# Two chained cross-attentions on eight cores: fp32 tails, packed inputs, whole values, finer waits, new orders and banks

### Which function is being tuned?

```python
# first layer, one head of width 256; left = x, right = ctx (154 rows)
q, k, v = left @ Wq, right @ Wk, right @ Wv
x = softmax(q @ k.T * 256 ** -0.5) @ v + left
# second layer, 16 heads of width 64; Q = x, K = V = ctx
Qh, Kh, Vh = (Q @ W_Q), (K @ W_K), (V @ W_V)          # reshaped to (B, H, rows, 64)
scores = Qh @ Kh.T / 8 + triu(full(-1e9), k=1)        # causal mask, 154 keys
out = (softmax(scores) @ Vh).reshape(...) @ W_O
x = Q + out
return (x - mean(x)) * rsqrt(var(x) + 1e-5) * ln_gamma + ln_beta
```

### Which lines change?

The host lays all inputs but gamma and beta into one array, piece after piece in the order of loading, each contiguous by partition, with context and first key weights together and x in two halves. The values of the second layer are computed from whole fp32 weights and context, so their high and low parts are gone. The tail values and tail probabilities are kept whole in fp32, one 32-row block for each head, and the tail product is a plain fp32 matmul of 32 rows by 64 columns for each head, in place of two fp32r matmuls of 128 rows for each pair. The turned probabilities are written in blocks of 32 columns. Low parts of wq, and most of wo, move from GpSimd to VectorE. Every item has a semaphore count of its own, waits stand between the matmuls of a product, projections go tile by tile, and banks and the orders of all engines are new. ScalarE's first wq part stands behind the first layer's exponentials. The last group is split into tiles 0, 1 and tiles 2, 3.

```diff
 # SyncE: loads
-            sp.dma_start(wk0_s[:, :, :], by_rows(wk0)).then_inc(wk0_in, 16)
-            sp.wait_ge(ctx_blank, 1)
-            sp.dma_start(ctx[:, :, 0:J], by_rows(ctxT)).then_inc(ctx_in, 16)
-            sp.dma_start(wq0_s[:, :, :], by_rows(wq0T)).then_inc(wq0_in, 16)
-            sp.dma_start(wv0_s[:, :, :], by_rows(wv0)).then_inc(wv0_in, 16)
-            sp.dma_start(x_cols[:, :, :], xT_v).then_inc(xT_in, 16)
...
+PACKED = (("first", KD * D + KD * JZ), ("wq0", KD * D), ("x0", KD * N // 2), ("x1", KD * N // 2), ("wv0", KD * D),
+          ("wk0h", KD * HALF), ("wq0h", KD * HALF), ("wk1h", KD * HALF), ("wv0h", KD * HALF), ("wv1h", KD * HALF),
+          ("mask", J), ("wq1h", KD * HALF), ("wo0h", PAIRS // 2 * D), ("wo1h", PAIRS // 2 * D))
...
+            for name, n in PACKED:
+                src = packed[at:at + P * n].rearrange("(p n) -> p n", p=P)
...
+                sp.dma_start(into[name], src).then_inc(loaded[name], 16)
+                at += P * n
 # orders, the beginning
     "tensor": """
-        warm, keys0, values0_main, mix, values0_tail, scores0 0, scores0 1, scores0 2, scores0 3, keys 0,
-        turn0 0, turn0 1, turn0 2, turn0 3, keys 1, keys 2, y 0, y 1, values_tail, keys 3, queries 0,
+        warm, keys0 0, keys0 1, mix 0, mix 1, scores0 3, scores0 0, scores0 2, scores0 1, values0_main,
+        values0_tail, turn0 0, turn0 1, turn0 2, turn0 3, keys 1, keys 0, y 0, y 1, keys 2, values 0, queries 0,
...
     "scalar": """
-        keys0_out, ctx_hi, wq_hi 0, values0_hi, exp0 0, exp0 1, exp0 2, exp0 3, keys_hi 0, wv_hi 0, turn0_hi,
-        keys_hi 1, keys_hi 2, wv_hi 1, wv_hi 2, y_hi 0, y_hi 1, wo_hi 0, wq_hi 1, wo_hi 1, keys_hi 3,
+        keys0_out 0, keys0_out 1, mix_out 0, mix_out 1, exp0 0, exp0 3, exp0 2, exp0 1, values0_main_hi,
+        values0_tail_hi, turn0_main_hi, wq_hi 0, turn0_tail_hi, turn0_tail_again, keys_hi 1, y_hi 0, wq_hi 1,
...
 # TensorE: values of the second layer
             def values(h):
-                pe.wait_ge(ctx_lo, 1)
-                pe.wait_ge(wv_lo, 2 * (h + 1))
+                pe.wait_ge(loaded[f"wv{h}h"], 16)
                 free_bank("values", h)
-                product(bank_of("values", h)[:, :], [tuple(c[:, k, :] for c in ctx_s) for k in range(KD)],
-                        [tuple(w[:, k, h * HALF:(h + 1) * HALF] for w in wv_parts) for k in range(KD)])\
-                    .then_inc(values_ready, 1)
+                whole(bank_of("values", h)[:, :], lambda k: ctx[:, k, 0:JM], lambda k: wv_s[:, h, k, :])\
+                    .then_inc(made["values"], 1)
 # TensorE: attend
-            def attend_tail(dst, g, pair, cols):
-                pe.matmul(dst, v_tail_hi2[pair][:, g, :], pt_tail[pair][:, cols], start=True, stop=False,
-                          skip_group_check=True)
-                pe.matmul(dst, v_tail_rest[pair][:, g, :], pt_tail[pair][:, cols], start=False, stop=False,
-                          skip_group_check=True)
...
+            def attend(g, r):
...
+                def turned(part, h):
+                    return pt[part, g % 2, :, tiles, h, :].rearrange("p b t n -> p t b n")
+
+                for h in range(HG):
+                    part, a = slice(h * TR, (h + 1) * TR), h % 2
+                    pe.matmul(rows[h // 2][pair_rows(a), 0:n], v_tail[part, g, :], turned(part, HG),
+                              start=True, stop=False, skip_group_check=True)
...
+                for h in range(HG):
+                    cols = slice((HG * g + h) * DK, (HG * g + h + 1) * DK)
+                    last = pe.matmul(rows[h // 2][pair_rows(h % 2), 0:n], v_main[:, cols], turned(slice(0, P), h),
+                                     start=False, stop=True, skip_group_check=True)
+                last.then_inc(made["attend"], 1)
 # ScalarE and VectorE: tail probabilities
-                for pair in range(2):
-                    r = pair_rows(pair)
-                    copy(pt_tail[pair][r, cols], bank_of(*user)[r, cols]).then_inc(tail_hi, 1)
...
-                    lo(pt_tail[pair][pair_rows(1 - pair), cols], bank_of(*user)[r, cols], pt_tail[pair][r, cols])\
-                        .then_inc(tail_lo, 1)
...
+                copy(pt[:, g % 2, :, tiles, HG, :],
+                     bank_of("tail", g, r)[:, 0:(tiles.stop - tiles.start) * P]
+                     .rearrange("p (t b n) -> p b t n", b=BLOCKS, n=TR)).then_inc(made["tail_out"], 1)
 # TensorE: waits inside a product (queries; scores and project likewise)
-                product(bank_of("queries", p)[:, :], [tuple(w[:, k, cols] for w in wq_s) for k in range(KD)],
-                        [tuple(y[:, k, :] for y in yT_s) for k in range(KD)]).then_inc(queries_ready, 1)
+                pe.wait_ge(*done("wq_hi", p // 2))
+                for k in range(KD):
+                    pe.wait_ge(*done("y_hi", k))
+                    pe.matmul(rows, wq_s[0][:, f, k, cols], yT_s[0][:, k, :], start=k == 0, stop=False)
+                pe.wait_ge(*done("wq_lo", p // 2))
+                for k in range(KD):
+                    pe.matmul(rows, wq_s[1][:, f, k, cols], yT_s[0][:, k, :], start=False, stop=False)
+                for k in range(KD):
+                    pe.wait_ge(*done("y_lo", k))
+                    last = pe.matmul(rows, wq_s[0][:, f, k, cols], yT_s[1][:, k, :], start=False, stop=k == KD - 1)
```

More of the change, by code:

```diff
@@ L28 @@
 HALF = 512
+BLOCKS = P // TR
 EPS = 1e-5
@@ L53 @@
[L53 to L57, removed]
@@ new lines @@
+        warm, keys0 0, keys0 1, mix 0, mix 1, scores0 3, scores0 0, scores0 2, scores0 1, values0_main,
+        values0_tail, turn0 0, turn0 1, turn0 2, turn0 3, keys 1, keys 0, y 0, y 1, keys 2, values 0, queries 0,
+        queries 1, scores 0 0, queries 2, scores 1 0, scores 2 0, scores 0 1, scores 1 1, scores 3 0, queries 3,
+        scores 2 1, values 1, keys 3, values_tail, turn 0, turn 1, scores 4 0, scores 3 1, scores 5 0,
+        scores 4 1, queries 5, queries 4, scores 6 0, scores 5 1, scores 6 1, turn 2, turn 3, scores 7 0,
@@ new lines, in listed, with places @@
+def listed(items):
+    return [(item.split()[0], *map(int, item.split()[1:])) for item in items.split(",")]
+ORDERS = {engine: listed(items) for engine, items in ORDERS.items()}
+BANK_USERS = [listed(users) for users in BANK_USERS]
+BANK_OF = {user: n for n, users in enumerate(BANK_USERS) for user in users}
+def places():
+    place = {}
+    for engine, items in ORDERS.items():
+        counts = {}
+        for item in items:
+            counts[item[0]] = counts.get(item[0], 0) + 1
+            place[item] = (engine, counts[item[0]])
+    return place
@@ L132, in bank_before, with range_of, sums_place, takers @@
     return users[at - 1] if at else None
-def cross_attention(nc, xT, ctxT, causal, wq0T, wk0, wv0, wq, wk, wv, wo, gamma, beta, out):
+def range_of(g, t):
+    return next(r for r, tiles in enumerate(RANGES[g]) if t in range(*tiles))
+def sums_place(t):
+    return next((n, tiles.index(t)) for n, tiles in enumerate(SUMS) if t in tiles)
+def takers(user):
+    kind, at = user[0], user[1:]
+    return {
+        "warm": lambda: (), "fill": lambda n: (),
+        "keys0": lambda m: (("keys0_out", m),), "mix": lambda m: (("mix_out", m),),
+        "values0_main": lambda: (("values0_main_lo",),), "values0_tail": lambda: (("values0_tail_lo",),),
+        "scores0": lambda t: (("exp0", t),),
+        "turn0_main": lambda: (("turn0_main_lo",),),
+        "turn0_tail": lambda: (("turn0_tail_lo",),),
+        "y": lambda m: (("y_add", m),),
+        "keys": lambda g: (("keys_lo", g),), "values": lambda h: (("values_out", h),),
+        "values_tail": lambda: (("values_tail_out",),), "queries": lambda p: (("queries_lo", p),),
+        "scores": lambda s, pair: (("exp", s, pair),),
+        "turn": lambda s: (("turned_out", s),), "tail": lambda g, r: (("tail_out", g, r),),
+        "attend": lambda g, r, pair: (("attend_lo", g, r, pair),),
+        "acc": lambda n: tuple(("centre", t) for t in SUMS[n]),
+    }[kind](*at)
+def readers_before(g):
+    if g == 0:
+        return tuple(("keys", other) for other in range(G))
+    if g == 1:
+        return ("values", 0), ("values", 1), ("values_tail",)
+    return (("attend", g - 2, len(RANGES[g - 2]) - 1),)
+def cross_attention(nc, packed, gamma, beta, out):
     es = ExitStack()
@@ L146, in split, with from_early @@
             return sb(name + "_hi", shape, F32R), sb(name + "_lo", shape, F32R)
[L149 to L154, removed]
+        blocks = sb("blocks", [P, 2, BLOCKS, NT, HG + 1, TR])
+        early = blocks[:, :].rearrange("p g b t h n -> p (g b t h n)")
+        def from_early(at, k, n):
+            return early[:, at:at + k * n].rearrange("p (k n) -> p k n", k=k)
+        wq0_s, wv0_s = (from_early(n * KD * D, KD, D) for n in range(2))
+        keys0, mix = (from_early(KD * (2 * D + n * J), KD, J) for n in range(2))
+        probs0 = from_early(KD * (2 * D + 2 * J), NT, JZ)
+        first = sb("first", [P, KD * (D + JZ)])
```

(85 more changed lines are left out.)

1004 lines of the change are left out of this document (498 added, 506 removed), and 3 rows, old and new, of the table FIRST_BANKS.

### What did one profiled run look like?

How to read it: one execution, slowest core, us unless ns; L and a number is a source line. 1 busy time by engine, 2 the same in 40 slices (tenths; PEclk the granted TensorE clock), 3 DMA queues, 4 the chain that set the end, 5 groups by cost and what they waited for, 6 DMA issues and landing times.

```text
span 99.4 us, 1643 instructions; the slowest of 8 cores (96.3 to 99.4 us)
## 1 busy us (share of the span) xinstructions
PE 86.2 (87%) x526; PEld 67.7 (68%) x526; DVE 59.8 (60%) x143; ACT 66.2 (67%) x213; POOL 48.1 (48%) x62
## 2 busy tenths in 40 slices
PE   5972999498769999999989999999999999999800
PEld 5952959195547977878965589855999649795800
DVE  1000013698956869659794978766777718358581
ACT  5020004899796998989899989967999788371100
POOL 5999000066950145968613994684055582503030
PEclk9999589999999999999999999999999999999998
DMA  1989899995100000000000000000000000000113
GB/s 26 225 133 337 162 242 364 385 309 187 53 0 0 3 3 0 0 0 7 0 0 0 0 0 0 0 7 3 0 3 0 0 0 0 7 0 0 49 56 106
DMA packets 5064, 6.63 MB, mean 67 GB/s; under 512 B 320, under 2 KB 3264, under 8 KB 5056
## 3 DMA queue, kind: packets, MB, share of 16 engines
q1 hardware_dynamic: 5056, 6.53, 22.9%
HBM read 6.00 MB, written 0.52 MB: 66 GB/s over the span
## 4 chain that ended last, share of the span: by engine, by line
PE 61%; DMA 13%; ACT 10%; issue 5%; DVE 4%; SPq 3%; POOLq 1%; DVEq 0%; POOL 0%
PE scores L789 14%; DMA wq_raw<-wq_dram 13%; PE acc L789 12%; PE job L789 9%; PE turned_main L936 8%; PE job L966 6%; PE job L996 2%; PE job L947 2%; PE job L949 2%; ACT pt_tail L406 2%; DVE keys_lo L637 2%; PE turned_main L789 2%; ACT keys_hi L406 2%; ACT v_tail_hi L406 1%; ACT exps L503 1%
## 5 line engine op out<-in xcount | busy, mean ns | idle before, releaser
L354 POOL TENSOR_TENSOR probs<-exps,inv_sums 128x512 f32<-128x512 f32 (+1 forms) x32 | 21.7, 702 | 20.9 <-DVE inv_sums L670 20.8
L503 ACT ACTIVATE exps<-scores,neg_max 128x154 f32<-128x154 f32 x64 | 24.2, 390 | 2.9 <-DVE neg_max L664 1.7
L664 DVE TENSOR_REDUCE neg_max<-scores 128x2 f32<-128x308 f32 x32 | 15.1, 476 | 6.8 <-PE scores L789 6.2
L360 POOL TENSOR_TENSOR cT_lo<-pt_main,cT_hi 128x512 fp32r<-128x512 f32 x4 | 5.1, 1277 | 16.6 <-ACT cT_hi L406 16.6
L503 ACT ACTIVATION_READ_ACCUMULATOR exps<-scores,neg_max 128x1 f32 x64 | 13.0, 204 | 0.0
L789 PE MATMUL scores<-keys_hi,qT_hi 128*128 128x308 f32 x32 | 11.6, 363 | 0.8 <-ACT exps L503 0.6
L789 PEld LDWEIGHTS scores<-keys_hi,qT_hi 128*128 128x128 f32 x32 | 6.1, 190 | 6.1 <-issue 3.4
L936 PE MATMUL turned_main<-ident,probs 128*128 128x128 f32 x64 | 9.8, 276 | 0.2 <-ACT pt_main L406 0.2
L789 PE MATMUL scores<-keys_lo,qT_hi 128*128 128x308 f32 x32 | 9.7, 304 | 0.0
L789 PE MATMUL scores<-keys_hi,qT_lo 128*128 128x308 f32 x32 | 9.7, 303 | 0.0
L936 PEld LDWEIGHTS turned_main<-ident,probs 128*128 128x128 f32 x64 | 7.4, 140 | 2.8 <-issue 2.0
(11 more groups left out here) (136 smaller groups left out, 214.2 us busy)
## 6 DMA issues: line engine op xcount, KB each, us to landing
pt_main<-wk_dram SPq DMA_DIRECT2D x2, 512.0 KB, 11.0
wq_raw<-wq_dram SPq DMA_DIRECT2D x2, 512.0 KB, 13.4
pt_main<-wv_dram SPq DMA_DIRECT2D x2, 512.0 KB, 12.4
wo_raw<-wo_dram SPq DMA_DIRECT2D x2, 512.0 KB, 13.5
x_cols<-xT_dram SPq DMA_DIRECT2D x1, 512.0 KB, 7.9
out_dram<-yT SPq DMA_DIRECT2D x4, 128.0 KB, 1.8
wk_s<-wk_dram SPq DMA_DIRECT2D x1, 256.0 KB, 3.2
wq_s<-wq0T_dram SPq DMA_DIRECT2D x1, 256.0 KB, 6.9
```

Of the source, the lines that this page charges most:

```text
L354: last = pool.tensor_tensor(dst, exps[:, s % RING, :, first:first + width], inv_sums[:, t, :].unsqueeze(2).broadcast_to([P, HG, width]), A ...
L360: return pool.tensor_tensor(dst, whole, hi.bitcast(F32), ALU.subtract)
L503: last = act.activation(exps[:, s % RING, h, :], bank_of("scores", s, pair)[:, a * J:(a + 1) * J], ACT.Exp, bias=neg_max[:, t, h:h + 1], a ...
L664: dve.tensor_reduce(neg_max[:, t, 2 * pair:2 * pair + 2], two, AX.X, ALU.max, negate=True)\
```

### How long did it take before?

| | before |
|---|---|
| device time, median of 3 | 102.06 us (101.37 to 102.07) |
| span of the profiled execution, slowest core | 99.4 us |
| TensorE matmul busy | 86.2 us (87%) |
| ScalarE busy | 66.2 us (67%) |
| VectorE busy | 59.8 us (60%) |
| GpSimd busy | 48.1 us (48%) |
| spans of the eight cores | 96.3 to 99.4 us |

### Did it help?

New time over old: 0.896, so faster.

| | before | after |
|---|---|---|
| device time, median | 102.06 us (101.37 to 102.12, 4 runs) | 92.9 us (91.44 to 101.48, 4 runs; undisturbed 91.44 and 91.54) |
| ratio | | 0.896, 95% interval 0.889 to 0.903 |
| span of the profiled execution, slowest core | 99.4 us | 89.7 us |
| ScalarE, VectorE, GpSimd busy | 66.2, 59.8, 48.1 us | 55.1, 56.8, 31.4 us |

What follows compares the result with a forecast made beforehand. Bounds: a head stage up to the first second-layer query product, then TensorE. 102.06 - 10.5 (head) + 2.3 (tail values, last keys) - 0.9 (values) + 1 (tails) + 1 (slack) = 95.0 us, stated as 94.5, range 90.5 to 98.8.

Steps and rivals of the forecast that it cites:

- a head 10.5 us shorter: Stage up to the first second-layer query product: queries begin at about 18 us instead of 28.72, 10.5 us earlier.
- a body 3.4 us longer: From first queries on: +2.3 us tail values and last keys, -0.9 values, +1 tail products, +1 less slack.
- exponentials of the first layer from 8 to 9 us on: Head: exponentials no longer wait for wq and their loads come first, so ScalarE's release moves from 16.27 to 8-9 us.
- The chain behind it: Head, from the exponentials' release to the first queries: 9 to 10 us, shorter by the splits removed, against about 12.4 before.
- what held the exponentials: Head: ScalarE's first wq part, ahead of the exponentials in order, waited 8.78 us for its load until 16.27 us.
- only its own work counts: Body: TensorE was busy 64.39 of 65.44 us at full clock, so only TensorE's work sets its length.
- 1 us of gaps: Body: less slack, queries and scores starved early because loads, VectorE and ScalarE crowd there, perhaps 1 us more.
- Tail values and last keys: Body: tail values (1.07 us) and last key product (about 1.2 us) now fall behind the first queries, +2.3 us.
- the values: Body: two plain fp32 products (1.9 us) replace a split one of six (1.39 us), one ahead of queries: -0.9 us.
- The tails: Body: four small fp32 tail products cost 1.0 to 2.0 us a group against 0.92, together +0.3 to +4, taken +1.
- the cheapest case: Body: the four tail products of a group overlap fully, 1.0 us a group against 0.92, together +0.3 us.
- The way to a slower kernel: Tail products don't overlap (+12.3 us) and VectorE's new work delays queries 2 us: about 106 us; slower by over 1%: 0.03.

### Why was the prediction right, and where its steps missed?

The prediction split the kernel in a head, up to the first query product of the second layer, and a body behind it. It said 94.5 us, between 90.5 and 98.8, by a head 10.5 us shorter and a body 3.4 us longer. It came to 91.5 us undisturbed, with a head 7.5 us shorter on the slowest core (6.7 us in the mean of the cores) and a body 2.1 us shorter. The head was 3.0 us worse than forecast and the body 5.5 us better, so the two misses largely cancelled: that the time fell into the range is in part luck.

**The main cause.** The gain is the start of the second layer's queries, brought forward from 27.1 to 20.4 us in the mean of the cores, with a body behind it that did not give that back but fell from 65.4 to 63.3 us. The head is shorter because of its orders on top of contiguous loads: with only the old orders put back into the changed kernel, queries began 4.1 us later and the time was 96.1 to 96.8 us; with only the loads back in short rows, queries began 2.5 us later and the time was 93.5 to 95.6 us. Orders, contiguous loads and unsplit values together, put into the kernel before, brought queries to 21.2 to 22.1 us on seven of eight cores; the orders without the loads made that kernel 1.1% slower. The body needs the lighter lists of ScalarE and VectorE: with 6.8 and 6.5 us of such work put back and nothing else changed, it grew by 5.4 us and the time was 96.9 us. That run does not say whether the lighter lists alone would have shortened the body before, since banks, orders and finer waits changed with them.

**The head, exponentials of the first layer from 8 to 9 us on: missed.** They began at 10.0 to 11.5 us, 11.5 on the slowest core. The first key, mix and score products stand ahead of them, and on that core the first two groups of eight matmuls took 2.42 and 2.50 us, twice what eight such matmuls take later (1.21 us); I had only looked at the landing of loads. The chain behind it, put at 9 to 10 us, took 9.7 us. So queries came at 21.2 and not at 18 us.

**The head, what held the exponentials: mostly wrong.** The prediction blamed ScalarE's wait of 8.78 us for the wq load, ahead of the exponentials in its list. But on the same core the first maximum, which an exponential needs, was only ready at 15.22 us, so the wait held the exponential at 17.34 us by 2.1 us; over the eight cores it held them by 0.6 us in the mean. Of the 4.8 us by which the exponentials came earlier, the other 4.2 us are scores that came earlier: TensorE no longer does the first layer's values, and waits for their load, ahead of them, and its other loads land sooner. A further 2.0 us are a shorter way from the first exponential to the first query (11.7 us before, 9.7 after). Orders and loads by themselves did not make these: with both, and unsplit values, put into the kernel before, that way still took 11.7 us on seven cores, and with the old orders in the changed kernel it took 9.4 us on the core that kept its clock. Waits between the matmuls of a product are among what the change has beyond that; none was tried alone.

**The clock, which the prediction left out.** Before, TensorE waited for loads at 6 to 10 us, and its granted clock then fell to 0.50 on seven of eight cores; after, it stayed at 1.00 on all until TensorE's last matmul. With the old orders put back, TensorE was idle from 12.4 to 16 us on one core, its clock was 0.50 from 16 us on, and the six cores whose clock fell there took 1.4 to 2.1 us longer from the first exponential to the first query than the one that kept it. The Trainium skill, "TensorE: Matmul & The Clock Gate", Part 1, says that an idle array falls back to 1.2 GHz and one kept busy runs at 2.4; the 0.50 behind these waits and the 1.00 elsewhere agree. It is not the whole of the late head: with only the orders changed in the kernel before, one core kept its clock at 1.00 and still began queries at 25.4 us.

**The body, "only its own work counts": wrong.** It rested on TensorE being busy 64.39 of 65.44 us. Records of matmuls overlap, so short waits between them do not show as idle. By the distance at which the same products follow one another undisturbed, the body before held 59.9 us of work and 5.5 us of gaps. After, it held 60.7 and 2.6 us. I had added 1 us of gaps; 2.9 us went.

**The added work: right for each of the two terms.** Tail values and last keys were put at +2.3 us and came to +2.1 us by their distances; the values were put at -0.9 us and came to -1.05 us. A plain fp32 half of the values took 1.88 us, forecast 1.9 for the pair of matmuls. With the tails the whole work of the body rose by 0.8 us, where the sum had +2.4 us.

**The tails: the cheapest case.** I gave +0.3 to +4 us and took +1. Four fp32 products of 32 rows and 64 columns took 1.02 us together, and a whole group 2.89 us against 2.94 before: no cost. The way to a slower kernel, no overlap at all and +12.3 us, did not happen (with its own terms it would have come to about 108 us, not 106). The Trainium skill, "TensorEngine Tiling (Array Packing)", Key Properties, has it that "Different tiles can execute LdWeights and Matmul in parallel", and the 1.02 us agree.

**Device time and span.** Device time fell by 10.5 us, the span of the slowest core by 9.7. In thirteen other executions of the kernel before, which took 101.0 to 102.5 us, device time is 1.8 us above the span of the slowest core each time, so the profiled one, of 99.4 us, took about 101.2 us by this estimate: a short one.

**What stays open.** Banks and orders can't be told apart: the new orders with banks dealt as before took 144 us, TensorE waiting 22.6 us for exponentials, which says that they need each other and nothing of what the banks bring by themselves. The finer waits were not tried alone. GpSimd's lighter load was not put back, so its share was not tried.

### What carries over to other kernels?

A long wait in a row is not what it costs. Look for what else the waiting item needed, and when that was ready: 8.78 us of wait for a load held the exponentials by 2.1 us, since the scores came late too.

Read TensorE's idle time from its weight loads or from the distances between equal matmuls before calling it the limit; a row of 98% busy hid 5.5 us of gaps in 65.4, and putting work back on ScalarE and VectorE cost 5.4 us in the very stretch that seemed TensorE's own.

An order list, the landing of its loads and the clock of TensorE work together: the better order alone made the kernel 1.1% slower, since it met loads that weren't there and, on most cores, an array that then ran at half clock. Try such parts together, and look at all cores, since the time is that of the unluckiest.

An earlier start of the long stretch is only worth what the stretch doesn't give back: nearly the same head in the old kernel began queries 5 us earlier in the mean and ended no earlier.

### What did the runs show of the hardware?

Four fp32 products in different blocks of 32 rows ran at once although two at a time write the same PSUM bank (heads 0 and 1 in one, 2 and 3 in the other): 1.02 us for the four, while two full-height products on different column halves take 1.01 us, so two in turn would have taken about twice as long. The Trainium skill, "TensorEngine Tiling (Array Packing)", Gotcha 1: PSUM Pressure, says that different row tiles can't access one bank at the same time; here their column halves differ too, and the measurement says that they can.

The granted clock in the rows was 1.00 from the start of every run, yet the first matmuls ran at half speed. After, on core 7, eight key matmuls of 154 columns took 2.42 us from 4.99 us on, and eight of the same shape 1.21 us from 18.87 us on; weight loads of 128 x 128 took 0.34 us up to about 9 us and 0.19 us later. A clock of 1.00 there does not mean full speed. How long it lasts differs from core to core: after, slow weight loads ended between 4 and 6.5 us on six cores, at 8.5 and 9.5 us on the other two, and these two began queries last (20.9 and 21.2 us). In other executions it lasted until 12.4 us (kernel before, core 0), 13.7 us (loads in short rows) and about 16 us (the new head in the kernel before, the core that began queries at 26.1 us), each time with 1.00 in the rows.
